# A mixer's front stage on one core: the small projection W_x in f16 halves, placed inside a later unit

## The chip, the cores and the metric

The kernel runs on one core of a Trainium2 chip. The metric is the device time of one execution in microseconds (us). The kernel before has a median of 2691.4 us over three runs (2689.73 to 2692.63).

A core has five engines with a program each: TensorE (PE in the profile; its weight loads are shown apart as PEld), VectorE (DVE), ScalarE (ACT), GpSimd (POOL) and SyncE (SP). An engine runs its program in order and waits for the others at semaphores. SyncE issues the DMAs of the part that matters here.

## The reference, cut to what matters

```
xn   = layernorm(x)                              # 2048 tokens x 1024
proj = xn @ W_in.T;  x, gate = halves of proj    # 2048 channels each
x    = silu(causal conv of 4 taps over tokens (x) + conv_b)
ssm  = x @ W_x.T                                 # 96 columns
ts, B, C = rms(ssm[:, :64]), rms(ssm[:, 64:80]), rms(ssm[:, 80:96])
dt   = softplus(ts @ W_dt.T + b_dt)              # 2048 channels
y    = scan over tokens of dt, B, C, x;  y = (y + x * D) * silu(gate)
s    = y @ W_out.T
out  = x_in + s * silu(ffn(xn))                  # a quantised FFN with low-rank terms
```

The change is in the product `x @ W_x.T` and in what stands between it and `ts @ W_dt.T`.

## The kernel before, in words

The 2048 tokens are cut into 4 chunks of 512 (C in the code), the 2048 channels into 16 tiles of 128 (DT). The kernel has a front stage, which makes everything that the scan needs (up to some 513 us), a barrier, and a scan stage, which takes the rest. The front stage is a list of 64 units, u = 16c + q, one for each chunk c and channel tile q. `place(u)` gives c and q; every engine has a loop over u that states what it does in each slot.

**A unit.** TensorE multiplies a tile of W_in with a chunk of xn (`unit`, L929): 24 products of 512 columns in f16, three for each of 8 blocks of the inner dimension (high by high, high by low, low by high, since each f32 operand is held as two f16 halves). The sums lie in one of three banks `main`. Tiles of W_in are converted into halves in the first chunk, stored by DMA, and loaded again in the later chunks (`reload_w`, L327), into three buffers `ww`.

**Behind a unit.** VectorE does the convolution (`conv`, L665: L669, L673 three times, L676, L679), ScalarE a tanh (L479), VectorE the rest of the silu (L686), which leaves u of that unit in `ub`, in f32. In slot u VectorE does the silu of unit u - 2 first and the conv of unit u - 1 later.

**W_x.** After the products of unit u TensorE does W_x of unit u - 2 (`w_x`, L944): four products in f32, one for each 128 tokens, with u as the stationary operand and a tile of W_x (96 columns) as the moving one. The trace counts eight passes (L953 x8). The sums of 16 units build up in the bank `ssm`, tokens on the partitions. A product with zeros opens the bank in each chunk (L950).

**The sums of a chunk.** When its 16 units are in, the next chunk's slots (the last chunk's: the tail) bring: at q = 2 VectorE copies the bank to `sm` (`ssm_out`, L692) and makes the sums of squares (`squares`, L696 to L703); at q = 3 ScalarE takes the root (`rms_root`, L483, with a table load), VectorE the reciprocal and four scaled copies (`rms`, L708 and L713), and TensorE turns ts and B into channel order (`turn_sm`, L961 and L965, into the two banks `misc`); at q = 4 ScalarE copies them out (`turn_ts`, L489 and L493) and VectorE makes the low half of ts (`ts_low`, L719).

**The dt products.** From slot 4 on TensorE does the products of ts with W_dt (`dt_product`, L975 and L976), 16 in a chunk, spread over the slots by `dt_slot(w) = 4 + w * 11 // 16`. They go through the same two `misc` banks by turns. A bank is free again once ScalarE has read it (`relu`, L504) and VectorE or ScalarE has taken the magnitude (L728 `negative` on VectorE, L514 on ScalarE). ScalarE then takes exp (L535) and log (L541), GpSimd adds up dt for four tiles (`dt_sum`, L869) and multiplies with u (`du`).

**Other work in the same slots.** VectorE: layernorm moments of the next chunk in slots 4 to 7 (L637), later its scaled copies and low halves. ScalarE: high halves of W_in in the first chunk (`weight_high`) and of xn. GpSimd: low halves of W_in in the first chunk (`weight_low`, L846), three small ops for each four units (`head`, L851; L860), du. VectorE converts small tables for the FFN in the first chunk (L824).

**The tail.** Behind unit 63 TensorE does the low-rank products of the FFN's first layer (`low_rank`, L979, products at L987) and W_x of units 62 and 63, then turns the last chunk's ts and B, then does its 16 dt products with low-rank and gate products (`gate_product`, L993, L999) between them. ScalarE and GpSimd convert the first gate weights there (L550, L878), and VectorE ends each dt with L754. After that comes the barrier.

## Time and profile before

| | |
|---|---|
| timed runs, median (range) | 2691.4 us (2689.73 to 2692.63) |
| profiled execution | 2698.02 us, span 2696.2 us |
| TensorE busy | 2631.2 us, 98% of the span |
| VectorE busy | 2377.9 us, 88% |
| GpSimd busy | 2022.3 us, 75% |
| ScalarE busy | 1579.3 us, 59% |
| mean granted TensorE clock | 0.991 |

These shares are means over the whole span, of which the front stage is about a fifth. GpSimd, for one, is at 19% to 28% between 200 and 400 us and at 75% over the span. So the stage has to be read by itself, by windows and timelines. Times in timelines count from the start of the span. In a timeline a row may stand for several instructions in sequence (xcount), and its duration runs from the start of the first to the end of the last. Matmuls overlap by a little, so a pace is read from start to start.

### The profile page before, as it was taken

To read this page: it belongs to the slowest core of one execution; us is meant where nothing else is said; L and a number is where in the kernel's file an instruction comes from. 1 tells how busy PE (TensorE), PEld (TensorE's weight loads), DVE (VectorE), ACT (ScalarE), POOL (GpSimd) and SP (SyncE) were. 2 spreads that over 40 slices of the span, in tenths; PEclk is the share of its full clock that TensorE was granted. 3 is DMA by queue.
4 is the path that set the end of the run, shared out by engine and by line. 5 is a ranking of instruction groups with operands and counts; after the bars stand their busy time and mean duration, and the time that the engine had idled before them with its cause. 6 is when DMAs were issued, how large, how long until landed. Compare 5 with 4: busy or idle time off the path is not lost.

```text
span 2696.2 us, 41684 instructions
## 1 busy us (share of the span) xinstructions
PE 2631.2 (98%) x14964; PEld 1528.7 (57%) x14964; DVE 2377.9 (88%) x2882; ACT 1579.3 (59%) x2670; POOL 2022.3 (75%) x976
## 2 busy tenths in 40 slices
PE   8999999999999999999999999989999998999999
PEld 4555554355555555555555555556666665555644
DVE  6988978799999988888888888899999999999920
ACT  4454645676777677777777777755555554545400
POOL 2312223499999998988898988888999898999811
PEclk9999999999999999999999999989999998999999
DMA  7755477466566545454545454665554649566531
GB/s 252 235 188 195 138 279 225 139 195 175 162 199 167 168 125 165 128 159 135 159 130 157 137 143 150 193 195 133 147 157 122 169 121 269 173 184 188 151 115 59
DMA packets 335245, 450.40 MB, mean 167 GB/s; under 512 B 166592, under 2 KB 177088, under 8 KB 330944
## 3 DMA queue, kind: packets, MB, share of 16 engines
q1 hardware_dynamic: 335040, 447.74, 56.0%
q8 instruction: 120, 1.97, 0.3%
q14 instruction: 85, 0.70, 0.1%
HBM read 312.92 MB, written 134.74 MB: 166 GB/s over the span
## 4 chain that ended last, share of the span: by engine, by line
PE 37%; DVE 19%; POOL 12%; issue 12%; ACT 0%; DVEq 0%; POOLq 0%; ACTq 0%
DVE inj L1655 10%; PE main_bank L1906 7%; PE main_bank L1908 7%; PE xtp_turned L1863 7%; POOL inj L1808 6%; DVE ysum L1675 6%; PE misc_bank L1908 4%; PE misc_bank L1906 4%; PE main_bank L1984 4%; POOL ysum L1821 3%; PE misc_bank L1984 2%; POOL work L1780 1%; PE main_bank L1919 1%; DVE xa L1725 1%; POOL ysum L1791 1%
## 5 line engine op out<-in xcount | busy, mean ns | idle before, releaser
L1808 POOL TENSOR_TENSOR inj<-dd,bb 128x2048 f32<-128x2048 f32 x255 | 1159.0, 4545 | 154.5 <-PE xtp_turned L1863 124.3
L1655 DVE TENSOR_TENSOR_SCAN inj<-ssm_decay,carry,inj 128x512 f32<-128x512 f32 x512 | 654.5, 1278 | 2.8 <-ACT ssm_decay L1495 2.0
L1863 PE MATMUL xtp_turned<-ident,inj 128*128 128x128 f32 x4096 | 625.5, 276 | 30.5 <-DVE inj L1655 23.9
L1655 DVE TENSOR_TENSOR_SCAN inj<-main_decay,carry,inj 128x512 f32<-128x512 f32 x512 | 651.7, 1273 | 0.1
L1863 PEld LDWEIGHTS xtp_turned<-ident,inj 128*128 128x128 f32 x4096 | 505.6, 142 | 237.6 <-DVE inj L1655 60.2
L1675 DVE SCALAR_TENSOR_TENSOR ysum<-xtp_turned,cT,ysum 128x512 f32<-128x512 f32 x692 | 510.3, 738 | 95.8 <-PE xtp_turned L1863 94.9
L1495 ACT ACTIVATE main_decay<-dd,aneg 128x512 f32<-128x512 f32 x511 | 351.3, 688 | 372.4 <-DVE inj L1655 372.2
L1495 ACT ACTIVATE ssm_decay<-dd,aneg 128x512 f32<-128x512 f32 x511 | 352.3, 689 | 284.7 <-DVE inj L1655 283.0
L1906 PE MATMUL main_bank<-xx,work 128*128 128x512 f16 x936 | 354.8, 379 | 0.2 <-ACT work L1508 0.2
L1908 PE MATMUL main_bank<-xx,work 128*128 128x512 f16 x936 | 354.7, 379 | 0.0
L1821 POOL TENSOR_TENSOR ysum<-ysum,work 128x512 f32<-128x512 f32 x239 | 305.8, 1280 | 10.4 <-ACT work L1543 10.4
L1887 PE MATMUL main_bank<-xx,work 128*128 128x512 f16 x960 | 232.8, 379 | 0.0
L940 PE MATMUL main_bank<-xx,work 128*128 128x512 f16 x1008 | 226.0, 381 | 5.2 <-DMA work<-w_s 4.4
L1543 ACT ACTIVATE work<-xtp_turned,cT 128x512 f32<-128x512 f32 x239 | 162.5, 680 | 80.8 <-POOL ysum L1821 61.5
L1984 PE MATMUL main_bank<-xx,work 128*128 128x512 f16 x768 | 185.9, 382 | 0.0
L1906 PE MATMUL misc_bank<-xx,work 128*128 128x512 f16 x472 | 178.9, 379 | 0.0
L1908 PE MATMUL misc_bank<-xx,work 128*128 128x512 f16 x472 | 178.9, 379 | 0.0
L940 PEld LDWEIGHTS main_bank<-xx,work 128*128 128x128 f16 x1008 | 98.9, 98 | 121.8 <-DMA work<-w_s 4.6
L860 POOL TENSOR_TENSOR taps<-halo,inj 128x12 f32<-128x12 f32 x36 | 9.5, 293 | 195.3 <-DVE halo L676 195.3
L1908 PEld LDWEIGHTS main_bank<-xx,work 128*128 128x128 f16 x936 | 91.6, 98 | 85.4
L1906 PEld LDWEIGHTS main_bank<-xx,work 128*128 128x128 f16 x936 | 91.6, 98 | 83.2 <-ACT work L1508 0.5
L1887 PEld LDWEIGHTS main_bank<-xx,work 128*128 128x128 f16 x960 | 94.0, 98 | 78.2
(249 smaller groups left out, 3978.4 us busy)
## 6 DMA issues: line engine op xcount, KB each, us to landing
bb<-bt_s SPq DMA_DIRECT2D x128, 512.0 KB, 6.3
work<-w_s SPq DMA_DIRECT2D x48, 512.0 KB, 3.8
work<-in_gu_q SPq DMA_DIRECT2D x88, 256.0 KB, 3.4
u_s<-inj SPq DMA_DIRECT2D x64, 256.0 KB, 4.3
dd<-dt_s SPq DMA_DIRECT2D x32, 512.0 KB, 7.9
gs_s<-work SPq DMA_DIRECT2D x63, 256.0 KB, 5.3
us<-u_s SPq DMA_DIRECT2D x60, 256.0 KB, 5.7
gs<-gs_s SPq DMA_DIRECT2D x60, 256.0 KB, 6.6
```

The lines of the kernel that those rows point to most:

```text
L940: mm = pe.matmul(main[u % 3][:, :], ww[:, u % 3, part, k * P:(k + 1) * P], xx[:, c, side, k, :], start=(k == 0 and part + side == 0), stop ...
L1495: act.activation(decay[j % 2][:, :], dtb[:, step % 2, j, :], ACT.Exp, scale=aneg[:, step % G * J + j, n:n + 1]).then_inc(s_dec, 1)
L1543: act.activation(ysum[:, step % 2, ADDS, :] if n == 0 else ev[:, :], turned[ADDS % 2][:, :], ACT.Copy, scale=cT[:, step // G * TPC + ADDS, ...
L1655: v.tensor_tensor_scan(inj[:, s % RING, j, :], decay[j % 2][:, :], inj[:, s % RING, j, :], carry[:, step % G * J + j, n:n + 1], ALU.mult, ...
L1675: v.scalar_tensor_tensor(dst, turned[t % 2][:, :], weight, dst, ALU.mult, ALU.add).then_inc(s_sum, 1)
L1808: pool.tensor_tensor(inj[:, e % RING, :, :], dub[:, step % 2, :, :], bb[:, e % (2 * B_PAIRS):e % (2 * B_PAIRS) + 1, :].broadcast_to([P, J, ...
L1821: pool.tensor_tensor(ysum[:, step % 2, ADDS, :], ysum[:, step % 2, ADDS, :], ev[:, :], ALU.add).then_inc(s_acc, 1)
L1863: mm = pe.transpose(turned[t % 2][:, j * P:(j + 1) * P], inj[:, s % RING, j, t * P:(t + 1) * P], ident[:, :])
L1887: mm = pe.matmul(gate_from(u)[:, :], gw[w % 2][:, part, h * P:(h + 1) * P], xx[:, c, side, h, :], start=(h == 0 and part + side == 0), sto ...
L1906: pe.matmul(dst[:, :], w, xx[:, p, 0, h, :], start=(h == 0), stop=False, skip_group_check=True)
L1908: mm = pe.matmul(dst[:, :], w, xx[:, p, 1, h, :], start=False, stop=False, skip_group_check=True)
L1984: mm = pe.matmul(bank[z % 3][:, :], y, (wo_hi, wo_hi, wo_lo)[w][:, i, half * T:(half + 1) * T], start=(i == 0 and w == 0), stop=(i == DT - ...
```

## The change

1. W_x is multiplied in f16 halves. Its table is split into a high and a low half once, at the start (`wxp`). For each unit ScalarE makes the high half of u (`u_high`) and GpSimd the low half (`u_low`), into two buffers `uh`. TensorE does three products of 512 columns (high by high, high by low, low by high), with W_x as the stationary operand, 96 columns wide, so the sums of a chunk lie with the 96 outputs on the partitions and 512 tokens beside each other. The zero product is gone.
2. These products stand in the middle of unit u + 3, between its fourth and fifth block, not behind unit u + 2.
3. At q = 2 `ssm_out` copies the 96 x 512 sums to `sums` and scales them; in the middle of unit q = 3 TensorE turns them by four transposes (`turn_sums`); `squares` copies the turned sums and goes on as before, at q = 3. The root, `rms`, `turn_sm`, `turn_ts`, `ts_low` and the store of B come one slot later each, and the dt products are spread by `5 + w * 10 // 16`.
4. `reload_w` waits for the stores of the buffers it needs instead of for all of them before the first.
5. In the tail, W_x of unit 61 comes ahead of the low-rank products of chunk 0, those of units 62 and 63 behind them; half of the low-rank products of chunk 1 stand ahead of `turn_sums`, the other half and half of those of chunk 2 behind it, ahead of `turn_sm`. The banks of the low-rank products change, and their copies (`low_high`, `low_low`) come at other places. In the scan stage the first turn waits for all early gates at once.

The diff, cut to its core (line numbers of waits that only count on by one are left out):

```diff
             def dt_slot(w):
-                return 4 + w * 11 // 16
+                return 5 + w * 10 // 16
...
                     def reload_w(u):
+                        w = u % DT
+                        if u < 2 * DT:
+                            sp.wait_ge(f_ws[w % 3], LEAD + 16 * fresh(w))
+                        if u - 3 < DT:
+                            sp.wait_ge(f_ws[u % 3], LEAD + 16 * fresh(u - 3))
                         sp.wait_ge(f_mm, LEAD + u - 2)
-                        sp.dma_start(ww[:, u % 3, :, :], w_s[u % DT]).then_inc(f_ww[u % 3], 16)
+                        sp.dma_start(ww[:, u % 3, :, :], w_s[u % DT]).then_inc(f_w[u % 3], 16)
...
                         k = c * G + w // J
                         act.wait_ge(f_pre, LEAD + c * DT + w + 1)
                         if k == 0:
-                            act.wait_ge(f_bl, LEAD + 4)
+                            act.wait_ge(f_bl, LEAD + 5)
                         if k == 2:
-                            act.wait_ge(f_bl, LEAD + 5)
+                            act.wait_ge(f_bl, LEAD + 6)
...
+                    def u_high(u):
+                        act.wait_ge(f_u, LEAD + u + 1)
+                        least(act, f_wx, u - 1)
+                        act.activation(uh[:, u % 2, 0, :], ub[:, u % 3, :], ACT.Copy).then_inc(f_uh, 1)
...
                         c, q = place(u)
+                        if u >= 2:
+                            u_high(u - 2)
                         if u + 2 < DT:
                             weight_high(u + 2)
-                        if c >= 1 and q == 3:
+                        if c >= 1 and q == 4:
                             rms_root(c - 1)
...
-                        if c >= 1 and q == 4:
+                        if c >= 1 and q == 5:
                             turn_ts(c - 1)
...
+                        if u == 0:
+                            act.wait_ge(f_const, LEAD + 96)
+                            act.activation(wxp[:, :, 0, :], wx_raw, ACT.Copy, scale=WS).then_inc(f_ap, 1)
```

```diff
-                            v.wait_ge(f_wx, LEAD + u - 2)
+                            v.wait_ge(f_ul, LEAD + u - 2)
                         v.scalar_tensor_tensor(ub[:, u % 3, :], main[u % 3][:, :], 1.0, xc[:, u % 2, :],
                                                ALU.add, ALU.mult).then_inc(f_u, 1)
 
                     def ssm_out(c):
                         v.wait_ge(f_wx, LEAD + (c + 1) * DT)
-                        least(v, f_tt, 2 * c)
-                        v.tensor_copy(sm[:, :, :].rearrange("p t s -> p (t s)"), ssm[:, 0:TPC * S3]).then_inc(f_sm, 1)
+                        least(v, f_tt, 3 * c)
+                        v.tensor_scalar(sums, ssm[0:S3, :], 1.0 / WS, None, ALU.mult).then_inc(f_sm, 1)
 
                     def squares(c):
-                        v.wait_ge(f_sm, LEAD + c + 1)
+                        v.wait_ge(f_tt, LEAD + 3 * c + 1)
+                        v.tensor_copy(sm[:, :, :].rearrange("p t s -> p (t s)"), sums_turned(c)[:, 0:TPC * S3]
+                                      ).then_inc(f_sm, 1)
+                        v.wait_ge(f_sm, LEAD + 2 * c + 2)
                         v.tensor_tensor(sq[:, :, :], sm[:, :, :], sm[:, :, :], ALU.mult).then_inc(f_rv, 1)
...
+                    v.wait_ge(f_ap, LEAD + 1)
+                    v.scalar_tensor_tensor(wxp[:, :, 1, :], wx_raw, WS, wxp[:, :, 0, :], ALU.mult, ALU.subtract
+                                           ).then_inc(f_bl, 1)
                     for u in range(LAST + 2):
                         c, q = place(u)
                         if u >= 2:
                             silu(u - 2)
-                        if c >= 1 and q == 2:
-                            ssm_out(c - 1)
                         if 1 <= c < C and q == 4:
+                            rms(c - 1)
+                        if 1 <= c < C and q == 5:
                             ts_low(c - 1)
...
@@ -800,11 +826,11 @@
                                 for half in range(2):
                                     low(2 * ((c + 1) * TPC + (q - 9) // 2) + half)
                         if c >= 1 and q == 2:
+                            ssm_out(c - 1)
+                        if c >= 1 and q == 3:
                             squares(c - 1)
-                        if c >= 1 and q == 3:
...
+                    def u_low(u):
+                        pool.wait_ge(f_uh, LEAD + u + 1)
+                        pool.tensor_tensor(uh[:, u % 2, 1, :], ub[:, u % 3, :], uh[:, u % 2, 0, :], ALU.subtract
+                                           ).then_inc(f_ul, 1)
...
                     for u in range(LAST + 2):
                         c, q = place(u)
+                        if u >= 2:
+                            u_low(u - 2)
```

```diff
                         for k in range(HK):
+                            if k == HK // 2 and c >= 1 and w == 3:
+                                turn_sums(c - 1)
+                            if k == HK // 2 and u >= 3:
+                                w_x(u - 3)
                             for part, side in ((0, 0), (0, 1), (1, 0)):
...
@@ -946,13 +983,22 @@
                         if w == 0:
                             if c == 0:
                                 pe.wait_ge(f_const, LEAD + 96)
-                            least(pe, f_sm, c)
-                            pe.matmul(ssm[:, :], zero[:, 0:P], zero[:, :], start=True, stop=False, skip_group_check=True)
-                        pe.wait_ge(f_u, LEAD + u + 1)
+                            least(pe, f_sm, 2 * c - 1)
+                        if u == 0:
+                            pe.wait_ge(f_bl, LEAD + 1)
+                        pe.wait_ge(f_ul, LEAD + u + 1)
+                        for part, side in ((0, 0), (0, 1), (1, 0)):
+                            mm = pe.matmul(ssm[0:S3, :], wxp[:, w, part, :], uh[:, u % 2, side, :],
+                                           start=(w == 0 and part + side == 0), stop=(w == DT - 1 and part == 1),
+                                           skip_group_check=True)
+                        mm.then_inc(f_wx, 1)
+
+                    def turn_sums(c):
+                        pe.wait_ge(f_sm, LEAD + 2 * c + 1)
                         for t in range(TPC):
-                            mm = pe.matmul(ssm[:, t * S3:(t + 1) * S3], ub[:, u % 3, t * P:(t + 1) * P], wx_sb[:, w, :],
-                                           start=False, stop=False, skip_group_check=True)
-                        mm.then_inc(f_wx, 1)
+                            mm = pe.transpose(sums_turned(c)[:, t * S3:(t + 1) * S3], sums[:, t * P:(t + 1) * P],
+                                              ident[0:S3, 0:S3])
+                        mm.then_inc(f_tt, 1)
...
                         if u < LAST:
                             unit(u)
                         if u == LAST:
+                            w_x(LAST - 3)
                             low_rank(0, 0, HK)
-                        if u >= 2:
+                        if u >= LAST:
                             w_x(u - 2)
                         if c < C - 1 and q in (8, 10, 12, 14):
                             for half in range(2):
                                 turn_x(2 * ((c + 1) * TPC + (q - 8) // 2) + half)
                         if 1 <= c < C:
-                            if q == 3:
+                            if q == 4:
                                 turn_sm(c - 1)
                             for w in dt_of(q):
                                 dt_product(c - 1, w)
-                    low_rank(1, 0, HK)
+                    low_rank(1, 0, 4)
+                    turn_sums(C - 1)
+                    low_rank(1, 4, HK)
+                    low_rank(2, 0, HK // 2)
                     turn_sm(C - 1)
                     def between(m):
-                        if m < 2 * DT and m // HK % 2 == 0:
+                        m += HK // 2
+                        if m // HK in (0, 2):
                             low_rank(2 + m // HK // 2, m % HK, m % HK + 1)
-                        elif m < 2 * DT:
-                            gate_product(m // HK // 2, m % HK)
                         else:
-                            gate_product(2 + (m - 2 * DT) // HK, m % HK)
+                            gate_product((m // HK) // 2, m % HK)
 
...
-                            pe.wait_ge(z_g, LEAD + t + 2)
+                        if s == 0 and t == 0:
+                            pe.wait_ge(z_g, LEAD + EARLY - 1)
```

The following rows are the programs of one engine in order, without times: line, operation, out<-in, columns, and in brackets the semaphores that it waits for.

First TensorE in the second chunk, around the first dt products. Before, L940 is the unit's products, L953 W_x, L975 and L976 the two halves of a dt product; main_bank, main_decay are banks of `main`, misc_back and misc_bank the two of `misc`, ssm_decay the bank `ssm`. f_tl says that ts and its low half are ready, f_nab that a bank was read out, f_ww0 that a tile of W_in is loaded.

```order
L975 MATMUL misc_back<-inj 128x512 [waits f_tl,f_bl]
L976 MATMUL misc_back<-inj 128x512
L975 MATMUL misc_bank<-inj 128x512 [waits f_ts]
L976 MATMUL misc_bank<-inj 128x512
L940 MATMUL main_decay<-xx,work 128x512 [waits f_u,f_ww0]
L940 MATMUL main_decay<-xx,work 128x512 x23
L953 MATMUL ssm_decay<-work,inj 128x96 [waits f_u]
L953 MATMUL ssm_decay<-work,inj 128x96 x3
L975 MATMUL misc_back<-inj 128x512 [waits f_nab]
L976 MATMUL misc_back<-inj 128x512
```

The same place after: L977 is the unit's products, L991 W_x, L1021 and L1022 the dt product. f_ul says that the low half of u is ready.

```order
L1021 MATMUL misc_back<-inj 128x512 [waits f_tl,f_bl]
L1022 MATMUL misc_back<-inj 128x512
L1021 MATMUL misc_bank<-inj 128x512 [waits f_ts]
L1022 MATMUL misc_bank<-inj 128x512
L977 MATMUL main_bank<-xx,work 128x512 [waits f_u,f_w1]
L977 MATMUL main_bank<-xx,work 128x512 x11
L991 MATMUL ssm_decay<-uh,work 96x512 [waits f_ul]
L991 MATMUL ssm_decay<-uh,work 96x512 x2
L977 MATMUL main_bank<-xx,work 128x512 x12
L1021 MATMUL misc_back<-inj 128x512 [waits f_nab]
L1022 MATMUL misc_back<-inj 128x512
L1021 MATMUL misc_bank<-inj 128x512 [waits f_nab]
```

W_x has moved from behind the unit to between its two halves of 12 products, and waits for f_ul instead of f_u. The first two dt products are followed by one unit as before, but then two dt products stand together where one stood.

Second ScalarE around the root of the second chunk. Before, L479 is the tanh, L483 the root with its table load, L489 and L493 the copies of the turned ts and B, L504 the relu. f_cv says that a conv is done, f_rv that the sums of squares are, f_tt that something was turned.

```order
L479 ACTIVATE main_bank<-work 128x512 [waits f_cv] x2
L479 ACTIVATE main_decay<-work 128x512 [waits f_cv]
L483 ACT_TABLE_LOAD
L483 ACTIVATE ms<-ms 128x12 [waits f_rv]
L479 ACT_TABLE_LOAD
L479 ACTIVATE main_bank<-work 128x512 [waits f_cv]
L489 ACTIVATE inj<-misc_back 128x512 [waits f_tt]
L493 ACTIVATE inj<-misc_bank 16x512 [waits f_tt]
L479 ACTIVATE main_bank<-work 128x512 [waits f_cv]
L504 ACTIVATE dd<-misc_back,bd 128x512 [waits f_ds1,f_pre]
```

After: L490 is the tanh, L563 the high half of u, L494 the root, L500 and L504 the copies, L515 the relu.

```order
L490 ACTIVATE main_bank<-work 128x512 [waits f_cv]
L563 ACTIVATE uh<-inj 128x512 [waits f_wx,f_u]
L494 ACT_TABLE_LOAD
L494 ACTIVATE ms<-ms 128x12 [waits f_rv]
L490 ACT_TABLE_LOAD
L490 ACTIVATE main_bank<-work 128x512 [waits f_cv]
L563 ACTIVATE uh<-inj 128x512 [waits f_wx,f_u]
L500 ACTIVATE inj<-misc_back 128x512 [waits f_tt]
L504 ACTIVATE inj<-misc_bank 16x512 [waits f_tt]
L490 ACTIVATE main_decay<-work 128x512 [waits f_cv]
L563 ACTIVATE uh<-inj 128x512 [waits f_wx,f_u]
L515 ACTIVATE dd<-misc_back,bd 128x512 [waits f_ds1,f_pre]
```

One op L563 now stands in every slot between two tanh, ahead of the root in its slot and ahead of the copies in the next; it waits for f_u, which VectorE's silu raises.

Third VectorE, from the silu of the third slot on. Before, L686 is the silu, L708 and L713 the norm, L719 the low half of ts, L637 the moments, L669 the first op of conv.

```order
L708 RECIPROCAL ms<-ms 128x12 [waits f_rq]
L713 TENSOR_TENSOR work<-work,ms 128x4x64 [waits f_rv]
L713 TENSOR_TENSOR work<-work,ms 128x4x64
L713 TENSOR_TENSOR work<-work,ms 128x4x16
L713 TENSOR_TENSOR cT<-work,ms 128x64
L686 SCALAR_TENSOR_TENSOR inj<-main_bank,work 128x512 [waits f_wx,f_us1,f_e]
L719 TENSOR_TENSOR inj<-misc_back,inj 64x512 [waits f_ts]
L637 BN_STATS stats<-dd 128x6 [waits f_x0]
L637 BN_STATS stats<-dd 128x6
L669 TENSOR_SCALAR work<-main_bank,inj 128x512 [waits f_mm]
```

After: L706 is the silu, L731 and L736 the norm, L657 the moments, L689 the conv.

```order
L706 SCALAR_TENSOR_TENSOR inj<-main_bank,work 128x512 [waits f_ul,f_us1,f_e]
L731 RECIPROCAL ms<-ms 128x12 [waits f_rq]
L736 TENSOR_TENSOR work<-work,ms 128x4x64 [waits f_rv]
L736 TENSOR_TENSOR work<-work,ms 128x4x64
L736 TENSOR_TENSOR work<-work,ms 128x4x16
L736 TENSOR_TENSOR cT<-work,ms 128x64
L657 BN_STATS stats<-dd 128x6 [waits f_x0]
L657 BN_STATS stats<-dd 128x6
L689 TENSOR_SCALAR work<-main_bank,inj 128x512 [waits f_mm]
```

The norm stood ahead of the silu, in one slot with the squares' successor; it now stands behind the silu of the next slot, ahead of the moments, and the low half of ts is no longer in this slot.

## Rows read from the trace of the kernel before

**Rows 1.** Windows: stretch, us; engines busy (x instructions); PEclk, DMA share, GB/s.

```profile
200.00:300.00 100.00, 99.46 (x537) 55.20 (x536) 87.30 (x154) 52.04 (x68) 18.70 (x24) 1.00 0.51 170
...
```

**Rows 2.** TensorE timeline, unit 35: start, us, engine, line, out<-in, shape, xcount.

```profile
260.37 5.34 PE L940 MATMUL main_bank<-xx,work 128*128 128x512 f16 x24
...
265.55 1.03 PE L953 MATMUL ssm_decay<-work,inj 128*128 128x96 f32 x8
...
266.41 0.60 PE L961 MATMUL misc_back<-ident,work 128*128 128x128 f32 x4
...
266.85 0.60 PE L965 MATMUL misc_bank<-ident,work 128*16 128x128 f32 x4
...
```

**Rows 3.** TensorE timeline: two tail groups, one scan-stage group.

```profile
456.36 5.30 PE L987 MATMUL xtp_turned<-xx,a 128*128 128x512 f16 x16
...
461.59 1.13 PE L953 MATMUL ssm_decay<-work,inj 128*128 128x96 f32 x8
...
1803.45 2.56 PE L1950 MATMUL misc_back<-work,xx 128*128 128x128 f16 x43
...
```

**Rows 4.** VectorE timeline, start of the third chunk, units 35 to 37.

```profile
258.05 0.55 DVE L696 TENSOR_TENSOR work<-work 128x384 f32<-128x384 f32 x1
...
259.56 0.69 DVE L686 SCALAR_TENSOR_TENSOR inj<-main_decay,work 128x512 f32<-128x512 f32 x1
...
263.43 0.22 DVE L708 RECIPROCAL ms<-ms 128x12 f32<-128x12 f32 x1
...
264.63 0.68 DVE L686 SCALAR_TENSOR_TENSOR inj<-main_bank,work 128x512 f32<-128x512 f32 x1
...
268.40 1.29 DVE L637 BATCH_NORM_STATS2 stats<-dd 128x6 f32<-128x512 f32 x2
...
269.72 0.81 DVE L669 TENSOR_SCALAR work<-main_bank,inj 128x512 f32<-128x512 f32 x1
...
273.75 0.69 DVE L686 SCALAR_TENSOR_TENSOR inj<-main_bank,work 128x512 f32<-128x512 f32 x1 [0.67 <-ACT main_bank L479]
...
```

**Rows 5.** Timelines of SyncE and TensorE around unit 17; brackets: idle before, releaser.

```profile
129.60 1.19 SPq L329 DMA_DIRECT2D work<-w_s  x1
...
137.45 7.04 PE L940 MATMUL main_bank<-xx,work 128*128 128x512 f16 x24 [4.40 <-DMA work<-w_s]
...
```

**Rows 6.** Waits of TensorE, 25 to 515 us: total us, times, longest us.

```profile
PE misc_back L975 <- DVE ab L728: 1.1, 2, 0.5
...
```

**Rows 7.** Timelines of GpSimd and VectorE, single places of the front stage.

```profile
106.96 3.40 POOL L860 TENSOR_TENSOR taps<-halo,inj 128x12 f32<-128x12 f32 x3 [5.75 <-DVE halo L676]
...
480.54 1.16 POOL L878 TENSOR_TENSOR work<-work 128x512 f16<-128x512 f32 x1
...
107.04 3.08 DVE L824 SCALAR_TENSOR_TENSOR ab<-dd,ab 32x2816 f16<-32x2816 f32 x1
...
310.41 4.01 DVE L679 TENSOR_TENSOR work<-work,corr 128x3 f32<-128x3 f32 x1
...
```

**Rows 8.** ScalarE timeline, the root of the second chunk's norms.

```profile
258.79 1.28 ACT L483 ACT_TABLE_LOAD   x1
...
260.08 0.21 ACT L483 ACTIVATE ms<-ms 128x12 f32<-128x12 f32 x1
...
```

**Rows 9.** Timelines of ScalarE, TensorE and VectorE in the tail.

```profile
465.33 0.63 ACT L550 ACTIVATE work<-work 128x512 f32<-128x512 f32 x1 [2.92 <-DMA work<-in_win]
...
471.43 0.66 PE L961 MATMUL misc_back<-ident,work 128*128 128x128 f32 x4 [1.96 <-DVE work L713]
...
473.59 0.59 PE L975 MATMUL misc_back<-inj 128*128 128x512 f16 x1 [0.80 <-DVE inj L719]
...
481.14 0.39 PE L975 MATMUL misc_bank<-inj 128*128 128x512 f16 x1
...
505.24 6.64 PE L999 MATMUL xtp_turned<-xx,work 128*128 128x512 f16 x30
...
512.05 1.29 DVE L754 SCALAR_TENSOR_TENSOR dd<-dd,ab 128x512 f32<-128x512 f32 x2 [0.31 <-ACT ab L529]
...
```

81 lines of the change are left out of this document (40 added, 41 removed).

## Prediction

> **What bounds the kernel now.** I first asked for the busy time of each engine in stretches of 100 us. The kernel falls into a front stage, up to some 513 us, which makes the inputs of the scan, and a scan stage behind a barrier. The change works on the front stage, so it acts on the time by moving that barrier. (In the scan stage it only lets the first turn wait for three early gates instead of two; whole gate products lie between, so I cost that at nothing.) In the middle of the front stage TensorE is busy 99.5% and VectorE 87% [rows 1]. TensorE's timeline of the third chunk shows it working without a gap: a unit's 24 products start within 5.18 us (260.37 to 265.55), its W_x products take 0.86, four transposes 0.44 [rows 2]. So TensorE's own instructions set the pace, and VectorE follows a unit behind with little to spare: conv of unit 35 begins at 269.72, 4.2 us after the unit's last product [rows 2, 4]. Last I read where TensorE waits in that stage: 4.40 us before unit 17, for a W_in tile that comes back from memory [rows 5], 1.1 us in two waits for L728, the op that empties a bank of the dt products [rows 6], and the tail behind the last unit, where DMA, ScalarE and VectorE take turns [rows 9].
>
> **What TensorE is given back.** W_x of a unit is 8 passes in 0.864 us before and becomes 3 products of 512 columns. 24 such products take 5.18, so one takes 0.216 and three 0.648: 0.216 saved a unit. From the start of unit 17 to the end of unit 63 the old order holds W_x of units 15 to 60 (46 x 0.864 = 39.7) and three zero products (0.65); the new one holds units 14 to 60 (47 x 0.648 = 30.5) and three turns of the sums (3 x 0.44 = 1.3). That is 8.6 us less.
>
> The new stationary operand is 96 columns wide between others of 128. Alternating 128 and 64 wide, 16 products of 512 take 5.23 us, 0.327 each; alternating 128 and 96, 43 products of 128 columns take 2.56 us, 0.06 each, close to the 0.054 that the rate of 0.216 for 512 gives [rows 3]. So 64 costs 0.11 at each change and 96 does not: I take 0.648, and 0.98 as the other end, a rival below. The Trainium skill has a rule here, "TensorEngine Tiling (Array Packing)", Key Properties: changing the tiling mode drains TensorE. By that rule applied to 96 wide the sum would be 21 us slower; the rows of 64 agree with it, those of 96 don't show it.
>
> **Up to unit 17: nothing.** The 14 units before it would give 3 us. But unit 17 starts when its W_in tile lands: SP orders it at 129.60, behind a store that it waits out, and TensorE waits 4.40 us for it [rows 5]. SP gets to that store after the last conversion tables, which hang on DMA. The finer waits of reload_w let SP pass 1 to 2 us earlier. Against that, two of those tables are converted on VectorE in 3.08 us, and GpSimd, caught at such a moment, took 3.40 us for three ops of 0.2 [rows 7]; u_low will be caught there, and TensorE with it, some 3 us at units 7 and 13. Both vanish in the 4.4 us. Value 0, range -2 to +2.
>
> **What VectorE's chain adds.** The W_x products themselves wait for nothing new: u_high on ScalarE (a 512-column copy, 0.63 [rows 9]) and u_low on GpSimd (1.16 [rows 7]) end some 2 us after silu, and the product comes most of a unit later still. Cost nothing; the cover is 5 us or more. But u_high waits for silu at the head of ScalarE's queue, and all behind it waits too: in one slot the table load (1.28) and the root (0.21) [rows 8], in the next the copy of the turned ts. Before, the root ran while VectorE was in conv.
>
> I add up VectorE from the start of unit q = 3 of a chunk, in us, with the durations of rows 4: conv 3.4; copy of the turned sums 0.55 and squares 1.51, together 5.5; silu 0.6, then idle for u_high, table and root, 2.2; rms 1.2, at 9.5; moments 1.3, conv 3.3, idle for tanh 0.67, at 14.8; silu 0.6, idle for u_high and the copy 1.3, ts_low 0.7, moments 1.3, conv 3.4, tanh 0.67, silu 0.6, moments 1.2, conv 3.3 and the first L728, an op like silu, 0.65: 28.5. TensorE wants that result, a free bank for the third dt product, after four units of 5.83, the sums' turn 0.44, the turn of ts and B 0.87 and one pair of dt products 0.86: 25.5. So it stops for 3.0, and 0.2 more at the fourth product: 3.2 us in the second chunk and 3.2 in the third. In the last chunk there are no moments, 3.8 less, and the bank is just in time. Two stops: +6.4 (0 if VectorE makes up the 3 us, +14 if one hold of 4 us [rows 7] falls into each). After the 4.40 us wait unit 17's products took 7.04 us instead of 5.34 [rows 2, 5], a low clock; I take one such fall behind the two stops, +1.7 (0 to 3.4). The old waits go, -1.1, and small ones of 0.1 to 0.2 come at later slots, +0.5.
>
> **The tail.** I count from 455.5, the end of unit 63's products. Before, ScalarE starts on the gate weights when they land, at +9.8, ts is turned at +15.9, the first dt product is at +18.1, and the first three dt steps take 7.6 us where later ones take 5.2 [rows 9], the clock being low. Now GpSimd holds a dt sum of 4.5 in front of u_low of unit 63, so W_x ends at about +10; eight low-rank products (2.6) come before the sums' turn, done at +13.6; copy, squares, root and rms take 3.3, but TensorE runs 16 more low-rank products (5.2) and turns ts at about +18.9, 3 us later than before. 2.4 of that comes back if the clock holds, as TensorE now works up to the turn; the idle ahead of W_x may cost half a fall of it, 0.9. The eight low-rank products that move forward gain nothing at the end: TensorE was done at 511.9, VectorE at 513.3 [rows 9]. With 0.3 for the extra hops: +1.8, range -0.5 to +4.5.
>
> **Sum** against the profiled execution (2698.02 us, span 2696.2): -8.6 - 1.1 + 6.4 + 1.7 + 0.5 + 1.8 = +0.7. The timed runs have a median of 2691.4, 6.6 below the profiled one; carried over, the forecast is 2692. Its own range is 2687 to 2697, about the 0.2% (5.4 us) that a measurement of this kernel can tell from no change.
>
> **Rivals.**
> 1. The stops don't come. VectorE loses 4.0 us in an L679 of 0.16 whenever GpSimd's dt sum holds it up [rows 7]; with u_low in front of the dt sum, L679, which follows the log by 0.6 us, may slip past, and VectorE runs ahead. Against it: the stop lies before a chunk's first dt sum. Then -8.6 - 1.1 + 0.5 + 1.8 = -7.4: 2684. Chance 0.24.
> 2. Slower by the port: L679 comes just behind the start of u_low, waits for its 1.16 and, if GpSimd's next op wins, for the dt sum's 4.5 too. VectorE being late already, each hold beyond those of before goes to TensorE. One more in the second chunk, one in the third and one in the tail, less the 2.5 that the lag allows: 3 x 4.5 - 2.5 = +11 on top of the +0.7: 2703. It decides once u_low and the dt sum run back to back over L679. The Trainium skill, "SBUF — State Buffer", section "SBUF: two separate sides", calls this port an exclusive lock held for a whole instruction; the 4.01 us agree, and who gets it next no row shows. Chance 0.22.
> 3. 96-wide products drain TensorE like 64-wide ones: 3 x 0.327 = 0.98, 0.33 more in each of 64 units, +21 on top of the +0.7: 2713. Rows 3 speak against it. Chance 0.05.
>
> The forecast has 0.47; 0.02 stays for anything else. The range 2682 to 2703 holds the forecast, rival 1 and the nearer half of rival 2. Faster by over 0.2%: rival 1 less its slow edge, and a little of the forecast, 0.24. Slower: rival 2 less its near edge, rival 3 and the forecast's upper edge, 0.28. Same: 0.48.
>
> **What the new profile would show.** Right: W_x in 0.65 us within a unit; unit 17 still starting near 137.5; in the second and third chunk a wait of TensorE of about 3 us at the second pair of dt products, ended by VectorE's op on the bank, and none in the last; ts turned in the tail some 19 us behind the last unit; the barrier where it was, give or take 5 us. Wrong: no wait over 1 us at those pairs (rival 1); an L679 of 5 us where u_low and a dt sum adjoin (rival 2); a unit that takes over 5.9 us with nothing waited for (rival 3).

## The result, and the profile after

| | before | after |
|---|---|---|
| timed runs beside each other, median (range) | 2691.24 us (2689.73 to 2692.63, 4 runs) | 2706.62 us (2703.38 to 2708.73, 4 runs) |
| ratio | | 1.0048, 95% interval 1.0033 to 1.0063 |
| profiled execution, span | 2698.02, 2696.2 | 2703.38, 2701.3 |

The changed kernel is 0.48% slower, 15 us, where the forecast was 2692 and its range ended at 2703. The two profiled executions differ by 5.4 us alone, so part of the 15 is a matter of which execution one looks at: the experiments below time the kernel before 98 more times, with medians of 2693.6 to 2695.0 per session and single values from 2688.7 to 2701.2.

The terms of the forecast can be read one by one. First TensorE's timeline of the changed kernel in unit 35, which answers to [rows 2] (start us, us, engine, line, operation, out<-in, shape, xcount):

```profile
260.31 0.81 PE L991 MATMUL ssm_decay<-uh,work 128*96 128x512 f16 x3
...
260.95 5.34 PE L977 MATMUL main_bank<-xx,work 128*128 128x512 f16 x24
...
266.13 0.49 PE L999 MATMUL xtp_turned<-ident,work 96*128 96x96 f32 x4
...
266.46 0.81 PE L991 MATMUL ssm_decay<-uh,work 128*96 128x512 f16 x3
...
```

The three W_x products (L991) take 0.64 up to the start of the next products. 96 columns wide they cost no more here than three 128 wide ones (3 x 0.216). The turn of the sums (L999) takes 0.33.

The norm's chain, ScalarE and VectorE of the second chunk; this answers to [rows 4, 8]:

```profile
159.85 0.63 ACT L563 ACTIVATE uh<-inj 128x512 f16<-128x512 f32 x1 [2.10 <-DVE inj L706]
...
161.79 0.21 ACT L494 ACTIVATE ms<-ms 128x12 f32<-128x12 f32 x1
...
```

```profile
162.04 0.23 DVE L731 RECIPROCAL ms<-ms 128x12 f32<-128x12 f32 x1 [2.22 <-ACT ms L494]
...
170.33 0.69 DVE L742 TENSOR_TENSOR inj<-misc_back,inj 64x512 f16<-64x512 f32 x1 [1.18 <-ACT inj L500]
...
181.47 0.69 DVE L751 SCALAR_TENSOR_TENSOR ab<-dd,misc_back 128x512 f32<-128x512 f32 x1
...
```

The copy of u (L563) waits for VectorE's silu, the table load and the root follow, and VectorE stands idle for 2.22 us ahead of its reciprocal; a slot later for 1.18 ahead of the low half of ts. So its op on the bank (L751) ends at 182.16. TensorE's timeline at the third dt product of the second and third chunk, and the units behind it:

```profile
182.21 0.39 PE L1021 MATMUL misc_back<-inj 128*128 128x512 f16 x1 [3.12 <-DVE ab L751]
...
183.25 4.44 PE L977 MATMUL main_bank<-xx,work 128*128 128x512 f16 x12
...
292.21 0.39 PE L1021 MATMUL misc_back<-inj 128*128 128x512 f16 x1 [3.12 <-DVE ab L751]
...
293.63 4.06 PE L977 MATMUL main_decay<-xx,work 128*128 128x512 f16 x12
...
```

There are the two stops of 3.1 us, and behind each 12 products take 4.44 and 4.06 instead of 2.75: the clock fell both times, to a granted mean of 0.62 and 0.68 over these rows. The last chunk has none there. TensorE's waits for that op in the front stage (engine, line, who is waited for: total us, times, longest), and its rows at units 17 and 18:

```profile
PE misc_back L1021 <- DVE ab L751: 7.6, 3, 3.1
...
```

```profile
137.56 2.76 PE L977 MATMUL main_bank<-xx,work 128*128 128x512 f16 x12 [2.17 <-DMA work<-w_s]
...
146.02 4.45 PE L977 MATMUL main_decay<-xx,work 128*128 128x512 f16 x12 [2.46 <-DMA work<-w_s]
...
```

Two waits for W_in tiles stand where one did in [rows 5], 4.6 us in all. In this pair of profiles unit 17 starts where the forecast had it (137.56 for 137.45), unit 19 2.0 us later than before (153.5 for 151.5). The third of the waits for L751, 1.4 us at unit 60, comes from one hold of L699 by GpSimd, as in [rows 7]; it is the only one of that length left. By groups of instructions up to 515 us (busy us, mean ns), the last op of conv before and after:

```profile
L679 DVE TENSOR_TENSOR work<-work,corr 128x3 f32<-128x3 f32 x64 | 41.8, 653 | 0.6
...
```

```profile
L699 DVE TENSOR_TENSOR work<-work,corr 128x3 f32<-128x3 f32 x64 | 29.9, 467 | 0.5
...
```

The tail and the barrier in TensorE's timeline, which answers to [rows 3, 9]:

```profile
468.42 0.85 PE L991 MATMUL ssm_decay<-uh,work 128*96 128x512 f16 x3 [2.55 <-POOL uh L908]
...
471.72 0.55 PE L999 MATMUL main_decay<-ident,work 96*128 96x96 f32 x4
...
477.34 0.65 PE L1007 MATMUL misc_back<-ident,work 128*128 128x128 f32 x4
...
516.92 7.61 PE L1933 MATMUL misc_back<-xx,work 128*128 128x512 f16 x24 [4.57 <-PEq L318]
...
```

and the barrier in the first profile of before:

```profile
514.44 5.34 PE L1887 MATMUL misc_back<-xx,work 128*128 128x512 f16 x24 [2.56 <-PEq L309]
...
```

W_x of unit 63 waits 2.55 us for its low half; the turn of the sums starts 12.6 us behind the last unit's end (459.1) and is done at +13.2, the turn of ts starts at +18.2. At the barrier TensorE is idle for 4.57, where it was 2.56, and the 24 products behind it take 7.61 instead of 5.34, at a granted clock of 0.70.

### The profile page after: what moved, and what is told of

Same layout as the page of the kernel before. It is cut to its first block, busy times and chain, and to the rows that moved or that the text cites. A ratio compares the mean times of both kernels' runs of the same rounds, so it can differ in the third digit from the quotient of the medians.

```text
span 2701.3 us, 41282 instructions
## 1 busy us (share of the span) xinstructions
PE 2624.5 (97%) x14656; PEld 1492.8 (55%) x14656; DVE 2378.4 (88%) x2887; ACT 1616.1 (60%) x2735; POOL 2100.0 (78%) x1040
## 4 chain that ended last, share of the span: by engine, by line
PE 37%; DVE 19%; POOL 12%; issue 12%; ACT 0%; DVEq 0%; POOLq 0%; ACTq 0%
DVE inj L1701 10%; PE main_bank L1952 7%; PE main_bank L1954 7%; PE xtp_turned L1909 7%; POOL inj L1854 6%; DVE ysum L1721 6%; PE misc_bank L1954 4%; PE misc_bank L1952 4%; PE main_bank L2030 4%; POOL ysum L1867 3%; PE misc_bank L2030 2%; POOL work L1826 1%; PE main_bank L1965 1%; DVE xa L1771 1%; POOL ysum L1837 1%
## 5 line engine op out<-in xcount | busy, mean ns | idle before, releaser
L977 PE MATMUL main_bank<-xx,work 128*128 128x512 f16 x1008 | 233.4, 383 | 5.3 <-POOL work L874 3.1
L908 POOL TENSOR_TENSOR uh<-inj,uh 128x512 f16<-128x512 f32 x64 | 77.6, 1213 | 191.4 <-ACT uh L563 191.3
L1589 ACT ACTIVATE work<-xtp_turned,cT 128x512 f32<-128x512 f32 x239 | 162.6, 680 | 80.9 <-POOL ysum L1867 61.6
L977 PEld LDWEIGHTS main_bank<-xx,work 128*128 128x128 f16 x1008 | 99.2, 99 | 125.7 <-issue 4.7
```

What stands on the lines that cost most here:

```text
L977: mm = pe.matmul(main[u % 3][:, :], ww[:, u % 3, part, k * P:(k + 1) * P], xx[:, c, side, k, :], start=(k == 0 and part + side == 0), stop ...
L1589: act.activation(ysum[:, step % 2, ADDS, :] if n == 0 else ev[:, :], turned[ADDS % 2][:, :], ACT.Copy, scale=cT[:, step // G * TPC + ADDS, ...
```

## The experiments

The first question was which difference is to be explained, so both kernels were profiled once more, side by side, without an edit.

> The kernel before once more, profiled. The profiled execution of before was 2698.0 us, its timed runs 2689.7 to 2692.6. If 2698.0 was an odd execution, this one is near 2691 and its trace shows where 7 us went: most likely no 4.4 us DMA wait at unit 17 and no low clock behind it (4.4 + 1.7 = 6.1). If the profile is always slower than the timed runs, it is near 2698 with the same rows.

> The changed kernel once more, profiled: 2703 to 2709. If executions differ by DMA alone, the difference from the first trace lies before unit 19; the waits at the third dt product of chunks 2 and 3 (3.1 us each) stay.

Measured: 2691.33 (span 2689.5) and 2704.67 (span 2702.6), 13.3 apart. The start of a unit's products, of the first and 65th scan and the end of the span, in us (second profiles):

| | unit 13 | 14 | 17 | 19 | 22 | 24 | 38 | 40 | 59 | 63 | first scan | 65th scan | end |
|---|---|---|---|---|---|---|---|---|---|---|---|---|---|
| before | 105.5 | 111.9 | 135.0 | 149.1 | 169.4 | 182.8 | 278.3 | 291.7 | 421.9 | 448.2 | 509.4 | 626.8 | 2689.5 |
| after | 106.6 | 118.0 | 138.5 | 155.0 | 174.6 | 192.6 | 284.5 | 302.6 | 427.1 | 454.2 | 518.2 | 636.6 | 2702.6 |
| difference | +1.1 | +6.1 | +3.5 | +5.9 | +5.2 | +9.9 | +6.3 | +11.0 | +5.2 | +6.0 | +8.8 | +9.8 | +13.0 |

This is the account of this pair: +5.9 by unit 19, +4.7 at each of the two stops, -10.7 of gain in the units between, +1.4 at unit 60, +2.8 in the tail, +1.0 at the barrier, +3.2 in the scan stage. The expectation on the changed kernel held: the 1.3 us between its two profiles lie ahead of unit 19 (155.0 for 153.5). That on before held in its size, 7 us, and not in its place: the DMA wait is still there, as 3.13 us at unit 17 and 1.58 at unit 18, only without a low clock behind it. Of the 7 us 2.1 are there by unit 63, 3.3 lie in the tail, where the first profile had a low clock [rows 9], and 2.8 behind the 65th scan, less 1.5 at the barrier.

The first number of the account differs most between executions. Seven profiles have the changed kernel's first chunk as it stands (the two of it, and those of five edited kernels below): unit 17 starts at 136.9 to 139.5 in them, unit 19 at 150.8 to 155.8, on the mean 1.8 and 3.1 us behind the two profiles of before. In the scan stage a window of the two kernels in the second profiles (us; busy of five engines; granted clock, DMA share, GB/s) shows:

```profile
1750.00:1800.00 50.00, 42.24 (x241) 26.42 (x240) 47.65 (x53) 27.35 (x47) 43.41 (x21) 0.90 0.75 214
...
```

```profile
1750.00:1800.00 50.00, 42.38 (x227) 25.97 (x226) 46.07 (x51) 27.11 (x48) 40.58 (x19) 0.86 0.62 190
...
```

At this seam of the scan stage the clock is at half for a fifth of the window, 10 us, in one execution (0.90) and for 14 in the other (0.86). The first profiles of both kernels have 0.86 there as well. No edit of the front stage touches these places, and from the 65th scan to the end it takes 2065.5 and 2062.7 us in the two profiles of before, 2065.8 and 2065.9 in those of the changed kernel: nearly all of the 3.2 us come from the second execution of before.

**The stops.** ScalarE's copy of u goes behind the root and behind the copies of ts:

```diff
-                        if u >= 2:
+                        late = c >= 1 and q in (4, 5)
+                        if u >= 2 and not late:
                             u_high(u - 2)
...
                             turn_ts(c - 1)
+                        if late:
+                            u_high(u - 2)
```

> The changed kernel with ScalarE's copy of u (u_high) behind the root in slot 4 and behind the copies of the turned ts in slot 5, instead of ahead of them. Theory (VectorE's chain, lengthened by that copy, stops TensorE at the third dt product): the 2.2 us idle ahead of VectorE's reciprocal goes to under 0.5, the 1.2 ahead of the low half of ts to about 0.6, the two waits of 3.1 us fall under 0.8 and the two falls of the clock behind them (1.7 each) go: 8 to 9 us faster than the changed kernel, some 2698. Rival (the waits come from the dt products' places and VectorE's load, not from ScalarE's order): waits stay above 2 us, under 2 us gained. Rival (GpSimd's u_low, now later, holds W_x): a new wait of W_x for u_low at units 20, 21, and no gain.

Measured: 2695.19 (11 runs) against 2694.64 of before, ratio 1.0006 (0.9997 to 1.0014); the changed kernel in the same session 2704.67. In its trace, ScalarE, VectorE and TensorE at the same place:

```profile
155.00 1.28 ACT L494 ACT_TABLE_LOAD   x1
...
```

```profile
156.97 0.22 DVE L734 RECIPROCAL ms<-ms 128x12 f32<-128x12 f32 x1
...
```

```profile
176.94 0.39 PE L1024 MATMUL misc_back<-inj 128*128 128x512 f16 x1 [0.62 <-DVE ab L754]
...
```

The table is loaded early, the reciprocal follows at once, and of the stop 0.62 us is left (0.61 in the third chunk); W_x waits for no low half at units 20 and 21. The theory held. In the traces the two stretches around the stops (units 19 to 24 and 38 to 40) give 8.0 us back. The timed runs lie 9.5 below the one run of the changed kernel beside them; the rest lies ahead of unit 19 (150.8 for 155.0), where this edit touches nothing. From unit 24 to unit 59 this kernel gains 7.8 us on before, which is the whole of what the W_x products give back.

**The tail and the barrier.** First the low-rank products of chunk 2 go back behind the dt products (and the copies of their results with them):

```diff
-                    low_rank(2, 0, HK // 2)
                     turn_sm(C - 1)
                     def between(m):
-                        m += HK // 2
```

> The changed kernel with the low-rank products of chunk 2 back behind the dt products in the tail, as before, instead of four blocks of them ahead of the turn of ts. Theory (the blocks moved forward leave TensorE without work at the barrier, 4.6 us instead of 2.6, and the clock falls for 6.8 us of the first gate products): the idle at the barrier is back near 2.6, no low clock behind it, ts is turned 1.4 us earlier: 2 to 4 us faster than the changed kernel. Rival (TensorE then idles ahead of the turn and its clock is low in the first dt products, as before): the gain at the barrier is given back there, within 1 us of the changed kernel.

Measured: 2705.95 (6 runs), ratio 1.0044 (1.0031 to 1.0057): no gain, as the rival has it. TensorE in the tail and at the barrier:

```profile
469.65 1.51 PE L991 MATMUL ssm_decay<-uh,work 128*96 128x512 f16 x3 [2.54 <-POOL uh L908]
...
470.96 4.52 PE L1030 MATMUL xtp_turned<-xx,a 128*128 128x512 f16 x8
...
520.74 5.34 PE L1931 MATMUL misc_back<-xx,work 128*128 128x512 f16 x24 [2.57 <-PEq L318]
...
```

The barrier is as it was before the change, 2.57 us of idle and 5.34 for the products. But in this execution the clock falls behind the wait for the low half: it is granted at 0.50 from 469.6 to 476.0, eight products take 4.52 instead of 2.68, and the turn of ts starts 19.7 us behind the last unit's end instead of 18.2. The rival had the low clock in the first dt products, and there it isn't. That the edit brings this fall is not shown: the ScalarE order alone, which leaves the tail as it is, has one at the same wait. Next the products that fill the barrier, on top of the ScalarE order:

```diff
+                    for _ in range(14):
+                        pe.matmul(low_bank[2][:, :], a4[:, 0, :], xx[:, 2, 0, 0, :], start=True, stop=True,
+                                  skip_group_check=True)
```

> On top of the ScalarE order: 14 further products of 512 columns behind TensorE's last gate product ahead of the barrier, into a bank that nobody reads. Theory (TensorE stands idle for 4.6 us at the barrier, its clock falls for 6.8 us, and the first gate products and turns of the scan stage take 2.3 us more): the idle is 1.5 to 2 us, the clock stays up, the stretch from the first scan to the 65th is 115.9 instead of 118.2: 2.3 us faster. Rival (the scan stage is not paced by TensorE there): the stretch stays at 118.

Measured: 2693.14 (10 runs), ratio 0.9994 (0.9984 to 1.0003). TensorE there:

```profile
515.44 5.34 PE L1939 MATMUL misc_back<-xx,work 128*128 128x512 f16 x24 [1.54 <-PEq L318]
...
```

The idle is 1.54, the granted clock of these products is 1.00, and from the first to the 65th scan it takes 115.9 us, where the ScalarE order alone takes 118.1. In that view it is the 2.3 us expected; the timed runs, some 1.5 us below the two other tests on the ScalarE order in the same session (2694.61 and 2694.8), agree but can't show it by themselves.

Then the chain of the tail itself:

```diff
-                        if u >= 2:
+                        if 2 <= u <= LAST:
                             u_low(u - 2)
...
+                    v.tensor_tensor(uh[:, (LAST - 1) % 2, 1, :], ub[:, (LAST - 1) % 3, :], uh[:, (LAST - 1) % 2, 0, :],
+                                    ALU.subtract).then_inc(f_ul, 1)
                     ssm_out(C - 1)
...
-                    low_rank(1, 0, 4)
+                    low_rank(1, 0, 3)
                     turn_sums(C - 1)
```

On ScalarE the root and the copies of ts go ahead of `gate_high(1, ...)`; this part is not printed.

> On top of the ScalarE order: in the tail VectorE makes the low half of u of unit 63 (GpSimd has a dt sum of 4.5 us in front of it), only three blocks of low-rank products stand ahead of the turn of the sums instead of four, and the root and the turned ts come ahead of the second gate weight on ScalarE. Theory (the tail loses its time in the chain u_low, W_x of unit 63, turn of the sums, norm, turn of ts): no wait of W_x of unit 63 (2.6 us now), ts is turned some 13 us behind the last unit instead of 19.7, and the barrier comes 4 to 6 us earlier against unit 63: 4 to 6 us faster than the ScalarE order alone, some 2690. Rival (the gate weights' arrival and their conversion pace the dt products): the barrier stays within 1.5 us.

Measured: 2694.8 (10 runs), ratio 1.0003 (0.9994 to 1.0013): no gain. GpSimd's dt sum and VectorE's new op:

```profile
453.55 4.50 POOL L905 TENSOR_TENSOR inj<-inj,ab 128x2048 f32<-128x2048 f32 x1
...
```

```profile
455.69 2.91 DVE L858 TENSOR_TENSOR uh<-inj,uh 128x512 f16<-128x512 f32 x1 [0.69 <-ACT uh L563]
...
```

An op of 0.7 us took 2.91 and ended 0.55 behind the dt sum. Whichever of the two engines made it, the low half came behind the dt sum: W_x waited 2.44 us for it here and 2.55 with GpSimd. So the second edit fills TensorE's wait and leaves the wait itself:

```diff
+                        if u == LAST + 1:
+                            low_rank(1, 0, 4)
                         if u >= LAST:
                             w_x(u - 2)
...
-                    low_rank(1, 0, 3)
+                    low_rank(1, 4, 6)
                     turn_sums(C - 1)
-                    low_rank(1, 3, HK)
+                    low_rank(1, 6, HK)
```

> On top of the ScalarE order: the tail edit of before (low half of unit 63 on VectorE, root ahead of the second gate weight), and now four blocks of low-rank products stand between W_x of units 62 and 63, two between W_x of 63 and the turn of the sums; 14 further products at the barrier. In the last tail run the low half still waited for GpSimd's dt sum (2.9 us for an op of 0.7), TensorE stood idle for 2.4 and its clock fell. Theory (idle and clock of TensorE ahead of the turn cost the tail): no idle ahead of W_x of unit 63, no fall of the clock near 458, ts turned 3 to 4 us earlier against unit 63, and no fall at the barrier: 5 us faster than the ScalarE order alone. Rival (gate weights pace it): under 2.5 us, all of it from the barrier.

Measured: 2689.0 (10 runs), ratio 0.9973 (0.9963 to 0.9983). TensorE at W_x of unit 63 and behind the barrier:

```profile
462.58 0.85 PE L998 MATMUL ssm_decay<-uh,work 128*96 128x512 f16 x3
...
508.76 5.34 PE L1945 MATMUL misc_back<-xx,work 128*128 128x512 f16 x24 [1.54 <-PEq L318]
...
```

No idle there, and a granted clock of 1.00 from 453.4 to 476 and behind the barrier. From unit 63 to the first scan it takes 61.6 us, against 65.5 with the ScalarE order alone, 64.0 in both profiles of the changed kernel, and 64.5 and 61.2 before. This version is 6.2 us faster than the ScalarE order alone, for 5 expected, and faster than both kernels.

**The first chunk.** Rows of the second profiles, before and after, tell the chain. SyncE's issues of before and after (start, us, line): the store of W_in tile 15, the b_s store, the reload for unit 17 (behind the load of W_dt):

```profile
113.97 0.32 SPq L325 DMA_DIRECT2D w_s<-work  x1
...
117.58 0.59 SPq L418 DMA_DIRECT2D b_s<-ab  x1
...
127.30 1.07 SPq L329 DMA_DIRECT2D work<-w_s  x1
...
```

```profile
119.39 0.32 SPq L334 DMA_DIRECT2D w_s<-work  x1
...
121.74 0.59 SPq L429 DMA_DIRECT2D b_s<-ab  x1
...
130.80 0.88 SPq L343 DMA_DIRECT2D work<-w_s  x1
...
```

and GpSimd, VectorE and TensorE of the changed kernel ahead of it:

```profile
108.90 3.08 DVE L850 SCALAR_TENSOR_TENSOR ab<-dd,ab 32x2816 f16<-32x2816 f32 x1
...
```

```profile
109.12 3.87 POOL L908 TENSOR_TENSOR uh<-inj,uh 128x512 f16<-128x512 f32 x1 [6.06 <-ACT uh L563]
...
117.24 2.12 POOL L874 TENSOR_TENSOR work<-bb,work 128x1024 f16<-128x1024 f32 x1
...
```

```profile
113.05 1.28 PE L991 MATMUL ssm_decay<-uh,work 128*96 128x512 f16 x3 [3.72 <-POOL uh L908]
...
138.51 2.76 PE L977 MATMUL main_bank<-xx,work 128*128 128x512 f16 x12 [1.98 <-DMA work<-w_s]
...
147.52 4.41 PE L977 MATMUL main_decay<-xx,work 128*128 128x512 f16 x12 [3.00 <-DMA work<-w_s]
...
```

VectorE converts a table in 3.08 us (L850), GpSimd's u_low beside it takes 3.87 instead of 1.16, W_x waits 3.72 for it, and the low half of tile 15 (L874) ends at 119.36. The store of that tile goes out at once (119.39). It, the b_s store, W_dt and the reload of unit 17 are in SyncE's queue one behind the other, and each is 3.4 to 5.4 us later than before. In the seven profiles with this first chunk the b_s store goes out at 120.0 to 122.3, and unit 17 starts 16.7 to 17.2 us behind it in every one; in the two profiles of before it is 17.4 and 18.7. The Trainium skill has the rule for the first link ("SBUF — State Buffer", section "SBUF: two separate sides": the port that the two engines share is held for a whole instruction); 3.87 beside 3.08 agrees, as does the op of 2.91 in the tail.

To test the chain, first its GpSimd end: the halves of W_in ahead of those of u on ScalarE and GpSimd.

```diff
-                        if u >= 2 and not late:
-                            u_high(u - 2)
                         if u + 2 < DT:
                             weight_high(u + 2)
+                        if u >= 2 and not late:
+                            u_high(u - 2)
```

> On top of the ScalarE order of the run before (copy of u behind the root): in the first chunk the halves of W_in come ahead of the halves of u on ScalarE and GpSimd. Theory (u_low ahead of weight_low on GpSimd, held for 3.4 us where VectorE converts a table, delays the stores of tiles 14 and 15, behind these the reload of unit 17 and so unit 17): no wait of TensorE for the low half of W_in at units 8 and 14 (4.1 us in all in that run), the store of tile 15 near 114 instead of 118, unit 17 starts near 135 instead of 137.1, unit 19 1 to 2 us earlier: 1 to 3 us faster than the ScalarE order alone. Rival (the DMA itself sets unit 17): unit 17 stays at 137, no gain.

Measured: 2694.61 (10 runs), ratio 1.0001 (0.9992 to 1.0011). Half right: unit 17 starts at 135.62, as expected, but the low half of u is late instead and W_x waits for it within unit 7:

```profile
73.52 1.51 PE L994 MATMUL ssm_decay<-uh,work 128*96 128x512 f16 x3 [4.37 <-POOL uh L911]
...
```

By unit 19 nothing is left (151.7 for 150.8). Then its SyncE end: the wait for the b_s store and the load of W_dt move behind the reloads.

```diff
                         if u == 14:
...
+                        if u == 16:
                             sp.wait_ge(f_bs, LEAD + 48)
...
-                        if u == 16:
+                        if u == 18:
                             act.wait_ge(f_const, LEAD + 128)
...
-                        if u == DT + 1:
+                        if u == DT + 3:
                             v.wait_ge(f_ap, LEAD + 11)
```

> On top of the ScalarE order: SyncE's wait for the b_s store and the load of W_dt behind it move from slot 14 to slot 16, behind the reloads of units 17 and 18; the conversions of W_dt go two slots later on ScalarE and VectorE. Theory (the wait of unit 17 is no fixed time: it hangs on the b_s store, which hangs on GpSimd's low half of W_in, so every delay of the first chunk is handed on): the DMA waits at units 17 and 18 (3.8 us in that run, 4.6 to 5.0 in the changed kernel) fall under 1 us in sum, unit 19 starts 4 to 6 us earlier, some 145.5, and the time falls by as much. Rival (DMA traffic of the stretch sets unit 17): the waits stay above 3 us.

> The kernel before with the same move of SyncE's wait for the b_s store to slot 16. Theory (unit 17 hangs on that wait before too): the DMA waits at units 17 and 18 (4.7 us in the second profile of before) fall under 1.5 us and the kernel is 3 to 5 us faster than before. If so, the wait ahead of unit 17 did not hide what comes before it, and the first chunk's delays of the changed kernel count in full. Rival (DMA traffic): no difference.

Measured: on top of the ScalarE order 2693.22 (10 runs), ratio 0.9990 (0.9980 to 1.0000); on the kernel before 2689.98 (10 runs), ratio 0.9979 (0.9969 to 0.9990). In both the DMA waits are gone but for 0.53:

```profile
114.92 2.76 PE L981 MATMUL main_bank<-xx,work 128*128 128x512 f16 x12 [2.37 <-POOL work L878]
...
145.98 2.76 PE L981 MATMUL main_bank<-xx,work 128*128 128x512 f16 x12 [0.53 <-DMA work<-w_s]
...
175.29 0.39 PE L1025 MATMUL misc_back<-inj 128*128 128x512 f16 x1 [3.75 <-DVE ab L755]
...
```

Unit 19 starts at 145.98 instead of 150.78, as expected, and at 144.63 in the kernel before with this edit instead of 149.08. The time of the kernel before falls by 5 us. That of the f16 kernel falls by only 2, which the two intervals can't tell from nothing: the stop at the third dt product is back with 3.75 us. By the rows the edit itself makes that stop. VectorE's conversion of W_dt, first with the ScalarE order alone, then with this edit:

```profile
137.79 2.28 DVE L837 SCALAR_TENSOR_TENSOR inj<-inj 64x2048 f16<-64x2048 f32 x1 [0.75 <-ACT inj L618]
...
```

```profile
151.23 2.28 DVE L838 SCALAR_TENSOR_TENSOR inj<-inj 64x2048 f16<-64x2048 f32 x1
...
```

It lay in slot 17, where VectorE was idle for 0.75 us before it and for 2.59 us soon behind it. Two slots later it stands between the squares and the silu, in the chain that ends with the op on the bank, and takes 3.5 us with the fill behind it. VectorE begins the conv of unit 18 5.5 us earlier than with the ScalarE order alone (145.49 for 150.98) and ends its op on the bank only 1.65 earlier (175.24 for 176.89). The move of SyncE's wait without this conversion in the chain was not run.

Without the wait ahead of it, unit 17 of the f16 kernel starts 1.3 us behind that of the kernel before, where 14 units at 0.216 should have put it 3.0 ahead. Measured against those 3.0, the first chunk costs the change some 4 us.

Last, the table conversion moves from slot 11 and 12 to 16 and 17. The b_s store, which needs it, goes along to slot 17, the load of W_dt to 18 and its conversion to slots 19 and 20:

```diff
-                        for at, m in ((5, 0), (11, 1)):
+                        for at, m in ((5, 0), (16, 1)):
...
-                        for at, m in ((6, 0), (12, 1)):
+                        for at, m in ((6, 0), (17, 1)):
```

> On top of the move of SyncE's wait: the second set of FFN tables is converted on ScalarE and VectorE in slots 16 and 17 instead of 11 and 12, so that no conversion of 3.1 us on VectorE lies beside GpSimd's low halves of units 10 to 13. Theory (the changed kernel loses its gain of the first chunk because GpSimd, with u_low in its queue, is held there): no wait for the low half of W_in at unit 14 (2.4 us now), the ops on halos at 108 us take 0.6 instead of 3.4, unit 16 starts 2.5 to 4 us earlier, near 124.5. VectorE then has the conversion in the second chunk, so the wait at the third dt product there may grow to some 5 us. Rival (GpSimd is late by the number of its ops, not by the conversion): the wait at unit 14 stays above 1.5 us.

Measured: 2698.79 (10 runs), ratio 1.0016 (1.0007 to 1.0026). GpSimd's op on the halos takes its 0.55 again, the wait at unit 14 is gone, and unit 15 starts at 119.0 instead of 121.6. Unit 16 gives 1.7 of that back in a wait that the profile ascribes to nobody. In the second chunk VectorE, with both conversions on top, stops TensorE three times (3.69, 2.58 and 4.19 us), more than expected:

```profile
125.50 1.28 DVE L686 TENSOR_TENSOR xx<-xtp_turned,xx 128x512 f16<-128x512 f32 x2
...
```

```profile
126.88 2.75 PE L981 MATMUL main_bank<-xx,work 128*128 128x512 f16 x12 [1.87 <-issue]
...
160.21 0.66 PE L1011 MATMUL misc_back<-ident,work 128*128 128x128 f32 x4 [3.69 <-DVE work L740]
...
180.75 0.61 PE L1025 MATMUL misc_back<-inj 128*128 128x512 f16 x1 [4.19 <-DVE ab L755]
...
```

The wait at unit 16 can be settled from the traces. Unit 16 is the first of the second chunk, and its code waits for the low halves of that chunk's xn, of which VectorE's L686 makes the last. L686 ends at 126.78, unit 16 starts 0.10 us later, and 0.10 or 0.11 stands in all ten profiles, the two of before among them, in which TensorE waits there. So with GpSimd's hold gone VectorE sets unit 16, and unit 17 still starts 0.4 us behind that of the kernel before with SyncE's move (132.70 for 132.33): the 3.0 us are not to be had by the time of unit 17.

**Joined.** The remaining runs join edits. First the halves of W_in ahead of those of u, the first tail edit and the products at the barrier:

> All three edits on top of the ScalarE order. If they add: 7 to 11 us faster than the ScalarE order alone, so 2684 to 2688, which would be below the kernel before (2691 to 2695). If the scan stage takes back what the front gives, within 3 us of the kernel before.

Measured 2689.34 (10 runs), ratio 0.9982 (0.9973 to 0.9991): 5.9 below the ScalarE order alone and 4.3 below the kernel before beside it, between the two expectations. Then SyncE's move and the second tail edit:

> Both edits on top of the ScalarE order. If they add: 9 to 11 us faster than the ScalarE order alone, 2684 to 2686. If the DMA is the bound in the first chunk: some 2690.

Measured 2689.61 (10 runs), ratio 0.9977 (0.9968 to 0.9987): not below the tail edit alone. The number is that of the second expectation, its reason is not: no wait for a W_in tile over 0.3 us is left. There is a stop of 4.10 us at the third dt product, behind the same conversion of W_dt, so most of the 5 us from SyncE's move are given back there. Last the second tail edit on top of the move of the tables:

> The same with the second tail edit and the filling at the barrier: some 5 us below the run above, if the tail's gain does not depend on the first chunk.

Measured 2694.49 (10 runs), ratio 1.0000 (0.9990 to 1.0009), 4.3 below the run without the tail edits, as expected.

## Why the prediction was wrong, point by point

**The step that failed** is "Up to unit 17: nothing", with its reason "Both vanish in the 4.4 us". It takes the wait of unit 17 as slack that ends at a fixed time, because "SP gets to that store after the last conversion tables, which hang on DMA". The rows say otherwise: in the profile of before the second table is converted by 110.12 [rows 7], and the store goes out at 118.75, behind the store of tile 15 (115.15) and a reload (117.91):

```profile
118.75 0.60 SPq L418 DMA_DIRECT2D b_s<-ab  x1
...
```

The store of tile 15 goes out as GpSimd's low half of that tile ends. So the end of the wait hangs on the GpSimd queue that the change loads, and moves with it: 16.7 to 17.2 us from the b_s store to unit 17 in all seven profiles. The delays that the step itself foresaw at units 7 and 13, some 3 us, were 3.1 in the first profile and 5.8 in the second, and TensorE stood just as long for the DMA behind them (4.6 and 5.0 us, for 4.4 and 4.7 before). What came of it is +0.1 at unit 17 and +2.0 at unit 19 in the first pair, +3.5 and +5.9 in the second, +1.8 and +3.1 on the mean of seven against two. At unit 17 that mean is still within the step's -2 to +2; the rest is lost at unit 18, where a second wait stands, of 2.46 and 3.00 us in the two profiles of the changed kernel, with a fall of the clock behind it. That unit 17 met its forecast in the first pair is luck: the store went out 1.95 us later there, and in the execution of before SyncE needed 10.85 us from it to the reload, where the changed kernel needs 9.1 to 9.3.

The counterweight, "The 14 units before it would give 3 us", failed as well: with GpSimd's hold and SyncE's wait both moved away, VectorE's low half of xn set unit 16.

This step is the largest single term and not the whole miss. In the second pair +0.7 was forecast and +13.0 measured, 12.3 more: 5.9 up to unit 19, 1.3 at the stops, 1.4 at unit 60, 1.0 in the tail, 1.0 at the barrier and 3.2 in the scan stage, less 1.5 that the units gave more.

**What TensorE is given back** was right: 0.648 a unit, -8.6 forecast from unit 17 on. In the second profiles the units from 19 to 63 give -10.7 outside the stops and unit 60, for -8.6, the -1.1 of the old waits and the +0.5 of small new ones.

**VectorE's chain** was right in place and size: 2.2 and 1.2 idle (2.22 and 1.18 measured), stops of 3.2 in two chunks (3.12 and 3.12), none in the last. Its price was short by one fall of the clock: 1.7 for one, but there are two, 9.4 in all for 8.1. The wait of 1.4 at unit 60 is the hold that the first rival makes vanish and the second multiplies; VectorE spends 29.9 us in that op where it spent 41.8.

**The tail**: +1.8 forecast, with the sums turned at +13.2 for +13.6 and ts at +18.2 for +18.9. From the end of unit 63's products to the first scan it is -1.1 in the first pair, whose execution of before had the low clock, and +2.1 in the second (the +2.8 of the account holds W_x inside unit 63 too). What was not counted is the barrier. The step says that the products moved forward "gain nothing at the end"; they cost, since TensorE is without work there for 4.6 us and the first products of the scan stage run at a low clock: 2.3 against an execution without such a fall, 1.0 against the second profile of before, which has a shorter one.

**The base.** The forecast carried over -6.6 from the profiled execution to the median of three runs. By 98 later runs that median lay some 3 us low, so of the 15 us about 3 are the base and 12 the change, or 10 with the one later run of the changed kernel (2704.67).

The rivals: 96 columns cost nothing more than 128. The holds of L679 became fewer, not more: eight of 2.9 to 4.2 us before, one after. So half of the first rival came true, and the stops came all the same, since they lie ahead of a chunk's first dt sum, as the prediction says against it. None of the three made the time. Two things stay open: how much of the first chunk's loss a move of SyncE's wait would give back if the conversion of W_dt stayed out of VectorE's chain, and why the clock stays low for 10 us at a seam of the scan stage in one execution and for 14 in three others.

## What to carry to other kernels

A wait is slack only if what ends it does not hang on the work that you delay: follow its releaser back to the engine that the change loads before you set the cost at nothing. On an engine that paces nothing, a new op costs through the queue behind it and through the port that it shares, so count what stands behind it and move that first; here one line of ScalarE's order was worth 8 us at the two stops. When you move a wait, look where the work behind it lands: here a conversion of 3.5 us that had lain in VectorE's idle time fell into its critical chain. Filler moved forward leaves a hole at the end: here 4.57 us without work for TensorE, and the 24 products behind it took 7.61 us instead of 5.34.

## What the runs showed of the hardware that was not expected

An elementwise op of VectorE on two operands waits for GpSimd's running op as the small op of conv does: 2.91 us for one of 0.7, ending 0.55 behind a dt sum of 4.50.

The same wait of TensorE cost its length alone in one execution and 1.7 us more in another. Unit 14 of the changed kernel's first profile (start us, us, ..., idle before):

```profile
115.18 4.45 PE L977 MATMUL main_bank<-xx,work 128*128 128x512 f16 x12 [2.37 <-POOL work L874]
...
```

Behind the same 2.37 us, with SyncE's wait moved, the 12 products at 114.92 took 2.76 (shown above). The granted clock over the two rows is 0.62 and 1.00. Behind 3.13 us at unit 17 it stays at 1.00 in the second profile of before, and behind 3.12 us at the first stop of the changed kernel it is 0.62. In the tail W_x of unit 63, behind 2.54 to 2.56 us of idle, took 0.85 us in four profiles and 1.51 or 1.52 in three. So a forecast of a clock fall behind one such wait is a chance, not a sum.
